# Other steps for the count tiles of a graph network's edge loop

## What was changed

Only the list of steps at which count tiles are built changes. Before, the 108 tiles stood one to a step, spread from step 4 to step 155, at the steps of gathered edges first. After, of every four steps the first takes two tiles, the second and third one each, and the fourth none; the gaps around steps 72 and 120 stay.

```diff
 def count_steps():
-    bounds, steps = [1] + EARLY_STEP + [U], []
-    room = [(end - first - 6) // 4 * 4 for first, end in zip(bounds, bounds[1:])][:EARLY]
-    wanted = [4 * round(BG * n / sum(room)) for n in room]
-    wanted[0] += BT - sum(wanted)
-    for first, end, n in zip(bounds, bounds[1:], wanted):
-        free = range(first + 3, end - 2)
-        light = [i for i in free if i % M]
-        heavy = [i for i in free if not i % M]
-        extra = n - len(light)
-        if extra > 0:
-            light += [heavy[j * len(heavy) // extra] for j in range(extra)]
-        else:
-            light = [light[j * len(light) // n] for j in range(n)]
-        steps += sorted(light)
-    return steps
+    bounds, steps = [1] + EARLY_STEP, []
+    for first, end in zip(bounds, EARLY_STEP):
+        steps += [first + 3 + 4 * j + t for j in range((end - first - 5) // 4) for t in (0, 0, 1, 2)]
+    return steps[:BT]
 
 
 COUNT_STEP = count_steps()
-assert len(COUNT_STEP) == len(set(COUNT_STEP)) == BT
+assert len(COUNT_STEP) == BT
```

## What the kernel has to compute

```python
for l in range(6):
    W = ssp(edge_attr @ mlp_w1[l] + mlp_b1[l]) @ mlp_w2[l] + mlp_b2[l]
    W = W * C[:, None]
    xf = h @ conv_w1[l]
    msg = xf[src] * W
    agg = segment_sum(msg, dst, N)
    h = h + (ssp(agg @ conv_w2[l] + conv_b2[l]) @ lin_w[l] + lin_b[l])
x = layernorm(x + h)
for l in range(3):
    agg = segment_sum(h[src], dst, N)
    z = (1.0 + eps[l]) * h + agg
    h = relu(z @ W1[l] + b1[l]) @ W2[l] + b2[l]
```

## The kernel as it stood

| | before |
|---|---|
| time, median of 3 runs | 4940.92 us (4936.58 to 4941.7) |
| the profiled execution: its time, its span | 4951.21 us, 4949.4 us |
| mean granted TensorE clock of that execution | 0.904 |
| TensorE busy | 4182.8 us (85%) |
| VectorE busy | 3128.2 us (63%) |
| GpSimd busy | 2747.7 us (56%) |
| ScalarE busy | 2195.0 us (44%) |
| chain that ended last, TensorE's share | 72% |

### One profiled run, no edit

How to read it: one execution, slowest core, us unless ns; L and a number is a source line. 1 busy time by engine, 2 the same in 40 slices (tenths; PEclk the granted TensorE clock), 3 DMA queues, 4 the chain that set the end, 5 groups by cost and what they waited for, 6 DMA issues and landing times.

```text
span 4949.4 us, 85605 instructions
## 1 busy us (share of the span) xinstructions
PE 4182.8 (85%) x25189; PEld 3195.2 (65%) x25513; DVE 3128.2 (63%) x8445; ACT 2195.0 (44%) x3696; POOL 2747.7 (56%) x2881
## 2 busy tenths in 40 slices
PE   1038989998998989989989999989989889999899
PEld 0027777776777766777767777767777667777544
DVE  4124767776777766767767767767777667677512
ACT  0014445554454544445544445544545444455412
POOL 4781666664656637666636666556666376666100
PEclk5569999998999998999989999989999999899999
DMA  5138444444444435444444444444444344444100
GB/s 219 62 126 276 122 121 126 127 127 111 128 123 124 128 102 143 123 123 133 126 112 126 121 121 125 126 116 122 127 124 126 106 135 123 120 128 125 55 1 11
DMA packets 334958, 596.76 MB, mean 121 GB/s; under 512 B 71210, under 2 KB 116724, under 8 KB 333716
## 3 DMA queue, kind: packets, MB, share of 16 engines
q1 hardware_dynamic: 221356, 394.88, 26.0%
q0 software_dynamic: 91200, 184.45, 15.1%
q10 hardware_dynamic: 21928, 11.64, 0.8%
HBM read 529.92 MB, written 60.77 MB: 119 GB/s over the span
## 4 chain that ended last, share of the span: by engine, by line
PE 72%; DVE 8%; issue 6%; ACT 6%; POOL 4%; DVEq 3%; DMA 2%; ACTq 0%; SPq 0%; POOLq 0%
PE ps_h L808 18%; PE ps_w L707 15%; PE ps_a L722 14%; PE ps_a L719 6%; PE ps_a L696 5%; POOL permuted L579 4%; PE ps_pair L915 4%; PE ps_pair L734 3%; ACT xc L1083 2%; ACT xc L1081 2%; DVE aggT L1428 2%; DVE counts L1504 2%; PE ps_pair L736 1%; DVEq L366 1%; DMA hid<-permuted 1%
## 5 line engine op out<-in xcount | busy, mean ns | idle before, releaser
L590 POOL DMA_INDIRECT rows<-node_table,src_all x2646 | 2517.1, 951 | 1645.6 <-issue 1049.7
L707 PEld LDWEIGHTS ps_w<-edge_w,hid 128*128 128x128 f32 x8064 | 1108.8, 204 | 419.3 <-issue 419.3
L1081 ACT ACTIVATE xc<-ps_h 128x512 f32<-128x512 f32 x1008 | 601.3, 597 | 1706.8 <-PE ps_h L808 1692.2
L707 PE MATMUL ps_w<-edge_w,hid 128*128 128x128 f32 x8064 | 1141.3, 288 | 51.3 <-ACT ps_w L1046 51.3
L808 PE MATMUL ps_h<-buffers,edge_w 112*128 112x512 f32 x2016 | 1184.3, 672 | 0.4 <-DMA buffers<-in_attr 0.4
L1575 DVE SCALAR_TENSOR_TENSOR hid<-xc,ps_h 128x512 f32<-128x512 f32 x1008 | 691.5, 686 | 628.8 <-ACT xc L1083 380.6
L722 PE MATMUL ps_a<-hot,ex_msg 128*128 128x32 f32 x5376 | 754.2, 285 | 59.7 <-DVE aggT L1428 55.1
L1083 ACT ACTIVATE xc<-xc,half_col 128x512 f32<-128x512 f32 x1008 | 727.8, 722 | 33.1
L722 PEld LDWEIGHTS ps_a<-hot,ex_msg 128*128 128x128 f32 x5376 | 687.4, 200 | 84.3 <-issue 69.8
L1046 ACT COPY ps_w<-seed_rows 128x512 f32<-128x512 f32 x1008 | 587.4, 583 | 142.8 <-DVE ex_msg L1447 139.1
L1428 DVE TENSOR_TENSOR aggT<-aggT,ps_a 128x128 f32 x1344 | 385.9, 287 | 217.8 <-PE ps_a L719 82.3
(11 more groups left out here) (231 smaller groups left out, 3177.4 us busy)
## 6 DMA issues: line engine op xcount, KB each, us to landing
buffers<-in_attr SPq DMA_DIRECT2D x672, 224.0 KB
buffers<-src_select SPq DMA_DIRECT2D x336, 256.0 KB
buffers<-attr_permuted SPq DMA_DIRECT2D x336, 224.0 KB
rows<-node_table,src_all POOLq DMA_INDIRECT x2646
permuted<-aggT SPq DMA_DIRECT2D x13, 896.0 KB, 18.9
hid<-permuted SPq DMA_DIRECT2D x56, 208.0 KB, 4.3
counts<-in_rec SPq DMA_DIRECT2D x4, 2652.0 KB, 32.4
hi_mid<-node_table SPq DMA_DIRECT2D x6, 1280.0 KB, 7.7
```

The lines of the kernel that those rows point to most:

```text
L590: pool.indirect_dma_start(out=rows[:, use % RS, t * F:(t + 1) * F], out_offset=None, in_=table[:, :], in_offset=bass.IndirectOffsetOnAxis( ...
L707: mm = pe.matmul(ps_w[u % 2][:, t * F:(t + 1) * F], hid[:, u % 2, t * P:(t + 1) * P], edge_w[:, EW_W2:EW_W2 + F], start=False, stop=(t == ...
L1081: act.activation(xc[:, u % 2, :], ps_h[u % 2][:, :], ACT.Exp).then_inc(exp_done, 1)
```

## Timing with the edit

New time over old: 0.9135, so faster.

The changed kernel takes 4511.55 us (median of 8 runs, 4507.94 to 4525.9) where the kernel before takes 4941.09 us: a ratio of 0.9135, 95% interval 0.9123 to 0.9147, 430 us less. In the profiled executions the span fell from 4949.4 to 4510.2 us and the mean granted TensorE clock rose from 0.904 to 0.947.

The account below looks back on a forecast made before the run. TensorE was taken to bound the edge loop. From 4941 us, less 251 of waits and 170 of slower products, plus 80 of short waits, came about 4600 us; predicted 4580 us, range 4400 to 4760.

Parts of the forecast that it names:

- Where the wait comes from: Edge loop: for 17 of a layer's 27 groups, product and previous group's addition share a step; 251.4 us in 102 waits.
- Slower products behind a wait: TensorE's products after a wait for the counts' addition: about 2 us added behind five in six waits, some 170 us.
- What two tiles on a step cost: Steps building two tiles: short TensorE waits of about half a microsecond stay, for 162 groups some 80 us.
- The other side: VectorE falls behind, each of 162 double steps waits over 2 us, kernel ends near 5100 us; slower given 0.07.
- The early end: Steps behind 125, after counting ends: they only become lighter; no time was put on it.

## Review

### Why the prediction was right

**The main cause.** TensorE sums a group of four count tiles, and VectorE then adds the sum to the matrix of counts. Before, for 17 of a layer's 27 groups, the next group's first tile stood one step behind the group's last. Its product on TensorE then had to wait for VectorE's addition in the same step. One free step between groups takes this wait away: 251.4 us in 102 waits became 54.8 us, and TensorE's busy time for the same products fell by 239 us, as the products behind each wait had run slow. Together these are 436 of the 439 us by which the span fell. With a group's four tiles on four steps in a row, no step free between groups and the counting still ended by step 126, the kernel took 5131.84 us with 144 such waits; with the free step alone, one tile to a step and counting until step 151, it took 4487.49 us.

**Where the wait comes from** was right, and its number was the best evidence there was: the order of steps gave 17 such groups in each of 6 layers, 102, and the table of waits had 102 times. In the variant without the free step the order gives 24 in each layer, 144, and 144 were measured.

**Slower products behind a wait** were forecast from single rows: 2 us behind five in six of the waits, 170 us. The mechanism was right, and filling the waits of the kernel before with useless products showed it: the time fell by 219 us, to 4724.86 us, although TensorE was kept from useful work for as long as before. The size was too low: 239 us. In the trace of the kernel before, products were slowed behind 93 of the 102 waits, not five in six, by some 2.6 us each on the mean; behind the other nine, of 2.2 to 2.6 us, none was, and why is open. The sum of the terms was about 4600 us, and the 4580 us then forecast lies 20 us below it without a reason. The measured 4511.55 us lies 88 us below the sum, of which this term is 69 us and the short waits below are 25 us.

**What two tiles on a step cost** was forecast at 80 us, half a microsecond for each of 162 groups, from the addition ending 2.4 us into TensorE's step with the product due at 1.84 us (the terms given, 0.49, twice 0.58 and 0.84 us, add up to 2.49 us). In the trace it ended 2.59 us in, and that wait was 0.73 us. All of them were 54.8 us in 96 waits: half a microsecond was right, but not each of the 162 groups waits. That such short waits would not slow what follows was right: the next first product took at most 1.11 us behind all 96, and the granted clock stayed at 1.00 over 224 us of counting. With one tile to a step these waits went to 3.7 us and the time fell by 24 us more, so the double step was a cost of the change, not a part of its gain.

**The other side**, VectorE falling behind with a tile at every step on the mean, did not come: it was busy for 83% of the counting stretch, and none of the waits for its additions was longer than 0.9 us.

**The early end** at step 125 was taken only to make the last steps of a layer lighter, and nothing was counted for it; that held in the main: with it and without the free step the kernel was 188 us slower than before, and without it and with the free step it was the fastest of all. An effect of some 20 us is not excluded: without the early end TensorE's busy time was 19 us higher, and why is open.

### What to carry to other kernels

When one engine's result is used by another in a rotating schedule, count in steps how far the user stands behind the maker, and compare the number of places where that distance is too short with the number of waits in the profile: here they agreed, and one free step between groups took the waits from 251.4 us to 3.7 us where each step built at most one tile. Price a wait of TensorE by what follows it as well: compare the duration of the same product behind a wait and far from one, and compare busy time, not only idle time, between two versions. If a wait can't be removed, products of no use in a free bank can return the second half of its price, here 219 of 430 us.

### What the runs showed of the hardware

The price of a short idle time was the surprise: waits of 2.2 to 2.8 us cost TensorE nearly the same time again (2.2 to 2.3 us each on the mean, in three comparisons: 239 us for 102 waits, 319 us for 144, 224 us for 102), while waits of 0.4 to 0.9 us, 96 of them in the changed kernel, cost nothing behind them. Not every longer wait did: behind the one of 2.18 us that ended at 2106.44 us in the kernel before, the first product took 1.10 us and the granted clock was 1.00 from 2104 to 2118 us. In the slow stretch behind the wait of 2.17 us the first product took 2.05 us against 1.10 us, a ratio of 1.86, and the granted clock (the last figure but two) was 0.66 on the mean in the 10 us from that wait on, against 1.00 in the 10 us that followed:

```profile
1407.00:1417.00 10.00, 7.83 (x31) 6.32 (x31) 4.37 (x11) 2.88 (x5) 5.02 (x6) 0.66 0.31 83
1417.00:1427.00 10.00, 9.95 (x68) 7.77 (x68) 7.73 (x22) 5.88 (x10) 5.99 (x7) 1.00 0.48 138
```

What lies between is time at the lower of the two levels, 1.2 GHz, against 2.4 GHz. That this is the whole price fits the means: one less the mean granted clock, times the span, is an estimate of the time lost to the lower level. It is 475 us before (0.904 of 4949.4 us) and 239 us after (0.947 of 4510.2 us), 236 us less, near the 239 us by which the busy time fell.

The Trainium skill, "TensorE: Matmul & The Clock Gate", section "HAM oscillation — how this bites in real kernels", describes a kernel in which a wait that comes back in every turn of a loop lowers the clock each time, so that the price is paid at every turn and not once. The waits there are longer ones, for a DMA; in that the price comes back the traces here agree: it was paid behind 93 of the 102 waits of the kernel before, and behind none of the same 102 places where products of no use stood in the wait.
